# Stores with the channels outermost, issued by ScalarE, a compact copy of every fourth position, and interleaved products

### Which function is being tuned?

```python
# x: (32, 64, 1024) f32, cond: (32, 128), four layers, C = 64, K = 3
def _layer(x, style, w, b, mw, mb, typ):
    s = style @ mw.T + mb
    weight = SCALE * w * s[:, None, :, None]
    demod = lax.rsqrt(jnp.sum(weight * weight, axis=(2, 3)) + EPS)
    weight = weight * demod[:, :, None, None]
    if typ == 'same':
        out = jax.vmap(_conv_same)(x, weight) + b[None, :, None]
    elif typ == 'upsample':
        out = jax.vmap(_conv_up)(x, weight.transpose(0, 2, 1, 3)) + b[None, :, None]
        out = _blur(out, 2.0 * blur_k, (1, 1))
    elif typ == 'downsample':
        xb = _blur(x, blur_k, (2, 2))
        out = jax.vmap(_conv_down)(xb, weight) + b[None, :, None]
    return out

out = x
for i, typ in enumerate(('same', 'upsample', 'same', 'downsample')):
    out = _layer(out, style, weights[i], biases[i], mod_w[i], mod_b[i], typ)
return x + out
```

### Which lines change?

The store of one half of the partitions (64 channels of two samples) takes the place of the store of two samples from all 128 partitions; ScalarE issues it, one quad later in its program, and the last quad's stores are one sample each. ScalarE copies every fourth position of x to a compact tile x3, from which a2 reads. The products bc2, bc1 and bc3 write their two halves to even and odd columns of the bank, s_sb and e_sb have the same order, and ot is written with a stride of two instead of two runs with a stride of four.

```diff
         dx_sb = bufs(sb, "dx_sb", 2, [P, 2, 2, NI])
+        x3 = sb("x3", [P, 2, NI])
         A_sb = bufs(sb, "A_sb", 2, [P, 2, K, C])
...
         t_sb = bufs(sb, "t_sb", 2, [P, 2, NQ])
-        s_sb = sb("s_sb", [P, 2, 2, NQ])
-        e_sb = sb("e_sb", [P, 2, 2, 2, NQ])
+        s_sb = sb("s_sb", [P, 2, NQ, 2])
+        e_sb = sb("e_sb", [P, 2, 2, NQ, 2])
         ot = bufs(sb, "ot", NO_T, [P, 2, L])
...
         dx_made = sem("dx_made")
+        x3_made = sem("x3_made")
         a2_done = sem("a2_done")
...
             def load(q, j):
-                wait(sp, a2_done, q - NX + 1)
+                wait(sp, x3_made, q - NX + 1)
                 wait(sp, d_made, q - NX + 1)
...
                     .then_inc(x_loaded[q % NX], 16)
-
-            def store(q, i):
-                sp.wait_ge(y02_made, 2 * q + i + 1)
-                sp.wait_ge(y13_made, 2 * q + i + 1)
-                sp.wait_ge(edge_put, q + 1)
-                b = 4 * q + i
-                sp.dma_start(out[b:b + 3:2], ot[q % NO_T][:, i]).then_inc(stored[q % NO_T], 16)
             for q in range(2):
...
                         load(q + 3, j)
-                for r in (range(LATE + 1) if q == LATE else range(q, q + 1) if q > LATE else ()):
-                    for i in range(2):
-                        store(r, i)
             for s in range(NO_T):
-                sp.wait_ge(stored[s], 32 * len(range(s, QUADS, NO_T)))
+                n = len(range(s, QUADS, NO_T))
+                sp.wait_ge(stored[s], 32 * n + (32 if s == (QUADS - 1) % NO_T else 0))
         @block.tensor
...
                 ins.then_inc(T_done, 1)
-            def part(q, bank, c0, blocks, moving):
+            def part(q, bank, blocks, moving):
                 for n, blk in enumerate(blocks):
...
                         for j in range(2):
-                            ins = pe.matmul(bank[j * C:(j + 1) * C, i, c0:c0 + NQ], Tw[q % NW][rows, blk, j, :],
+                            ins = pe.matmul(bank[j * C:(j + 1) * C, i], Tw[q % NW][rows, blk, j, :],
                                             moving(rows, j, n), start=(n == 0), stop=(n == len(blocks) - 1),
...
                 return ins
+            def parity(bank, h):
+                return bank[:, :, h::2]
+
+            def half(bank, h):
+                return bank[:, :, h * NQ:(h + 1) * NQ]
+
             def product_a2(q):
...
                 pe.wait_ge(T_sums, 3 * (q + 1))
-                pe.wait_ge(x_loaded[q % NX], 32 * (q // NX + 1))
                 wait(pe, y02_made, 2 * q)
-                a = xin[q % NX]
-                part(q, bank, 0, (B_SS, B_SS + 1, 0),
-                     lambda rows, j, n: a[rows, j, 3 + 4 * n:3 + 4 * n + 4 * NQ - 3:4]).then_inc(a2_done, 1)
+                pe.wait_ge(x3_made, q + 1)
+                part(q, bank[:, :, 0:NQ], (B_SS, B_SS + 1, 0), lambda rows, j, n: x3[rows, j, n:n + NQ]).then_inc(a2_done, 1)
             def product_bc2(q):
...
                 a = dx_sb[q % 2]
-                part(q, bank, 0, (B_S, B_S + 2, 0), lambda rows, j, n: a[rows, j, 0, n:n + NQ])
-                part(q, bank, NQ, (B_S + 1, B_S + 3), lambda rows, j, n: a[rows, j, 1, n:n + NQ]).then_inc(bc2_done, 1)
+                part(q, parity(bank, 0), (B_S, B_S + 2, 0), lambda rows, j, n: a[rows, j, 0, n:n + NQ])
+                part(q, parity(bank, 1), (B_S + 1, B_S + 3), lambda rows, j, n: a[rows, j, 1, n:n + NQ]).then_inc(bc2_done, 1)
             def product_a13(q):
...
                     return lambda rows, j, n: d_sb[rows, j, of, 1 + 2 * n:1 + 2 * n + 2 * NQ - 1:2]
-                part(q, bank, 0, (B_U, B_U + 2, 0), odd(0))
-                part(q, bank, NQ, (B_U + 1, B_U + 3), odd(1)).then_inc(a13_done, 1)
+                part(q, half(bank, 0), (B_U, B_U + 2, 0), odd(0))
+                part(q, half(bank, 1), (B_U + 1, B_U + 3), odd(1)).then_inc(a13_done, 1)
             def product_bc1(q):
...
                 pe.wait_ge(s_made, 2 * (q + 1))
-                part(q, bank, 0, (8, 4, 0), lambda rows, j, n: dd_sb[rows, j, 0, 0, n:n + NQ])
-                part(q, bank, NQ, (6, 2), lambda rows, j, n: dd_sb[rows, j, 0, 1, n:n + NQ]).then_inc(bc1_done, 1)
+                part(q, parity(bank, 0), (8, 4, 0), lambda rows, j, n: dd_sb[rows, j, 0, 0, n:n + NQ])
+                part(q, parity(bank, 1), (6, 2), lambda rows, j, n: dd_sb[rows, j, 0, 1, n:n + NQ]).then_inc(bc1_done, 1)
             def product_bc3(q):
...
                 pe.wait_ge(e_made, 4 * (q + 1))
-                part(q, bank, 0, (7, 3), lambda rows, j, n: dd_sb[rows, j, 1, 0, n:n + NQ])
-                part(q, bank, NQ, (5, 1), lambda rows, j, n: dd_sb[rows, j, 1, 1, n:n + NQ]).then_inc(bc3_done, 1)
+                part(q, parity(bank, 0), (7, 3), lambda rows, j, n: dd_sb[rows, j, 1, 0, n:n + NQ])
+                part(q, parity(bank, 1), (5, 1), lambda rows, j, n: dd_sb[rows, j, 1, 1, n:n + NQ]).then_inc(bc3_done, 1)
             p_e = p_h[:, 0]
...
                                    scale=pcol(W_S0, 2 * q + j)).then_inc(T_evac, 1)
+            def make_x3(q):
+
+                act.wait_ge(padded, NX)
+                act.wait_ge(x_loaded[q % NX], 32 * (q // NX + 1))
+                wait(act, a2_done, q)
+                act.activation(x3[:], view(xin[q % NX][:], 3, ((XW, 2), (4, NI))), ACT.Copy).then_inc(x3_made, 1)
+
             def evac_t(q):
...
                                    scale=pcol(W_D3, 2 * q + i)).then_inc(t_made, 1)
+
+            def store(q, j):
+                act.wait_ge(y02_made, 2 * q + 2)
+                act.wait_ge(y13_made, 2 * q + 2)
+                act.wait_ge(edge_put, q + 1)
+                b = 4 * q + 2 * j
+                act.dma_start(out[b:b + 2].rearrange("i c l -> c i l"), ot[q % NO_T][j * C:(j + 1) * C])\
+                    .then_inc(stored[q % NO_T], 16)
+
+            def store_sample(q, i, j):
+                act.wait_ge(y02_made, 2 * q + i + 1)
+                act.wait_ge(y13_made, 2 * q + i + 1)
+                act.wait_ge(edge_put, q + 1)
+                act.dma_start(out[4 * q + 2 * j + i], ot[q % NO_T][j * C:(j + 1) * C, i]).then_inc(stored[q % NO_T], 16)
             act.wait_ge(put["FT"], 1)
...
             evac_T(0)
+            make_x3(0)
             evac_H(1)
...
                     evac_H(q + 1)
+                for r in (range(LATE + 1) if q == LATE + 1 else range(q - 1, q) if q > LATE + 1 else ()):
+                    for j in range(2):
+                        store(r, j)
                 if q + 1 < QUADS:
+                    make_x3(q + 1)
                     evac_T(q + 1)
...
                     make_A(q + 3)
+            for i in range(2):
+                for j in range(2):
+                    store_sample(QUADS - 1, i, j)
         @block.vector
...
                     dve.wait_ge(t_made, 2 * q + i + 1)
-                    dve.scalar_tensor_tensor(out=s_sb[:, i], in0=p_c[(q + 1) % 2][:, i].rearrange("p (h n) -> p h n", h=2),
+                    dve.scalar_tensor_tensor(out=s_sb[:, i], in0=p_c[(q + 1) % 2][:, i].rearrange("p (n h) -> p n h", h=2),
                                              scalar=pcol(W_D3, 2 * q + i),
-                                             in1=t_sb[q % 2][:, i].unsqueeze(1).to_broadcast([P, 2, NQ]),
+                                             in1=t_sb[q % 2][:, i].unsqueeze(2).to_broadcast([P, NQ, 2]),
                                              op0=ALU.mult, op1=ALU.add).then_inc(s_made, 1)
...
                         dve.scalar_tensor_tensor(out=e_sb[:, i, w],
-                                                 in0=p_c[q % 2][:, i, w * NQ:(w + 1) * NQ].unsqueeze(1).to_broadcast([P, 2, NQ]),
+                                                 in0=p_c[q % 2][:, i, w * NQ:(w + 1) * NQ].unsqueeze(2)
+                                                 .to_broadcast([P, NQ, 2]),
                                                  scalar=pcol(W_D3, 2 * q + i), in1=s_sb[:, i],
...
                 wait(dve, stored[q % NO_T], 32 * (q // NO_T))
-                n = NQ - 2
+                n = 2 * NQ - 4
                 for i in range(2):
                     dve.wait_ge(e_made, 4 * q + 2 * i + par + 1)
-                    o = ot[q % NO_T][:, i]
-                    dve.scalar_tensor_tensor(out=view(o, 4 + par, ((2, 2), (4, n))),
-                                             in0=bank[:, i].rearrange("p (h n) -> p h n", h=2)[:, :, 1:1 + n],
-                                             scalar=pcol(W_D3, 2 * q + i), in1=e_sb[:, i, par, :, 1:1 + n],
+                    dve.scalar_tensor_tensor(out=ot[q % NO_T][:, i, 4 + par:4 + par + 2 * n - 1:2], in0=bank[:, i, 2:2 + n],
+                                             scalar=pcol(W_D3, 2 * q + i),
+                                             in1=e_sb[:, i, par].rearrange("p n h -> p (n h)")[:, 2:2 + n],
                                              op0=ALU.mult, op1=ALU.add).then_inc(signal, 1)
```

### Where does the old version spend its time?

The page is one execution under the profiler, slowest core; times in us unless marked ns, Lnnn a source line. Parts: engine busy times, 40 slices in busy tenths (PEclk is TensorE's granted clock), DMA queues, the critical chain, the costliest instruction groups (busy, mean ns, idle before and its releaser), DMA issues.

```text
span 242.4 us, 5841 instructions
## 1 busy us (share of the span) xinstructions
PE 160.7 (66%) x2585; PEld 113.4 (47%) x2585; DVE 131.9 (54%) x185; ACT 48.8 (20%) x110; POOL 74.5 (31%) x101
## 2 busy tenths in 40 slices
PE   8979889999999999999999801996970000000000
PEld 5649555666657768867878601873540000000000
DVE  8996483696499696694793992039982000000000
ACT  2335323041223242333323100320100000000000
POOL 7664330834459540730600088018000000000000
PEclk9758999999999999999999975899996555555555
DMA  6770004014005111111152115111111111111111
GB/s 182 232 189 3 0 3 176 0 21 160 3 0 190 54 55 55 55 55 53 57 173 89 53 55 201 58 55 53 55 53 53 53 53 53 53 53 53 53 53 44
DMA packets 9144, 17.62 MB, mean 73 GB/s; under 512 B 4480, under 2 KB 5024, under 8 KB 9120
## 3 DMA queue, kind: packets, MB, share of 16 engines
q1 hardware_dynamic: 9056, 17.24, 19.8%
q10 hardware_dynamic: 64, 0.02, 0.0%
HBM read 8.87 MB, written 8.39 MB: 71 GB/s over the span
## 4 chain that ended last, share of the span: by engine, by line
PE 42%; DVE 12%; SPq 9%; issue 7%; POOL 2%; DMA 1%; ACT 1%; POOLq 1%; DVEq 0%
PE p_c L520 24%; PE p_h L505 5%; PE p_k L487 5%; SPq L365 5%; SPq L357 4%; DVE ot L902 3%; PE p_k L470 2%; DVE e_sb L890 2%; DMA xin<-in_x_dram 1%; DVE pvec L776 1%; POOL dx_sb L225 1%; DVE cid L780 1%; PE p_h L591 1%; POOLq L46 1%; PE p_h L584 1%
## 5 line engine op out<-in xcount | busy, mean ns | idle before, releaser
L520 PE MATMUL p_c<-dd_sb,Tw 64*64 64x256 f32 x576 | 34.5, 377 | 1.4 <-DVE e_sb L890 1.4
L902 DVE SCALAR_TENSOR_TENSOR ot<-p_c,pvec,e_sb 128x508 f32<-128x508 f32 x32 | 34.4, 1175 | 1.7 <-PE p_c L520 1.5
L890 DVE SCALAR_TENSOR_TENSOR e_sb<-p_c,pvec,s_sb 128x512 f32<-128x512 f32 x32 | 21.8, 743 | 21.9 <-PE p_c L520 21.9
L520 PE MATMUL p_c<-xin,Tw 64*64 64x256 f32 x192 | 23.6, 632 | 15.1 <-POOL Tw L217 13.6
L225 POOL TENSOR_TENSOR dx_sb<-xin 128x1032 f32<-128x1032 f32 x8 | 19.0, 2378 | 34.9 <-issue 32.6
L520 PEld LDWEIGHTS p_c<-dd_sb,Tw 64*64 64x64 f32 x576 | 23.9, 132 | 9.0 <-DVE e_sb L890 2.3
L487 PE MATMUL p_k<-R_sb,F_st 64*64 64x192 f32 (+1 forms) x576 | 22.0, 300 | 0.7 <-ACT Tw L709 0.7
L487 PEld LDWEIGHTS p_k<-R_sb,F_st 64*64 64x64 f32 x576 | 20.3, 135 | 4.0 <-issue 3.9
L879 DVE SCALAR_TENSOR_TENSOR s_sb<-p_c,pvec,t_sb 128x512 f32<-128x512 f32 x16 | 11.3, 745 | 18.9 <-PE p_c L520 18.8
L871 DVE TENSOR_TENSOR dd_sb<-d_sb 128x2064 f32<-128x2064 f32 x8 | 20.4, 2548 | 0.3
L520 PEld LDWEIGHTS p_c<-xin,Tw 64*64 64x64 f32 x192 | 8.2, 152 | 26.0 <-POOL Tw L217 14.6
(11 more groups left out here) (139 smaller groups left out, 171.7 us busy)
## 6 DMA issues: line engine op xcount, KB each, us to landing
xin<-in_x_dram SPq DMA_DIRECT2D x16, 512.0 KB, 5.3
out_dram<-ot SPq DMA_DIRECT2D x16, 512.0 KB
wn<-in_L_cond_weights_dram SPq DMA_DIRECT2D x1, 192.0 KB, 3.4
mwn<-in_L_cond_mod_w_dram SPq DMA_DIRECT2D x1, 128.0 KB, 2.3
xe<-in_x_dram SPq DMA_DIRECT2D x2, 64.0 KB, 10.3
cn<-in_cond_dram ACTq DMA_DIRECT2D x1, 16.0 KB, 2.1
bn<-in_L_cond_mod_b_dram ACTq DMA_DIRECT2D x1, 1.0 KB
bn<-in_L_cond_biases_dram ACTq DMA_DIRECT2D x1, 1.0 KB
```

What stands on the lines that cost most here:

```text
L520: ins = pe.matmul(bank[j * C:(j + 1) * C, i, c0:c0 + NQ], Tw[q % NW][rows, blk, j, :], moving(rows, j, n), start=(n == 0), stop=(n == len( ...
L890: dve.scalar_tensor_tensor(out=e_sb[:, i, w], in0=p_c[q % 2][:, i, w * NQ:(w + 1) * NQ].unsqueeze(1).to_broadcast([P, 2, NQ]), scalar=pcol ...
L902: dve.scalar_tensor_tensor(out=view(o, 4 + par, ((2, 2), (4, n))), in0=bank[:, i].rearrange("p (h n) -> p h n", h=2)[:, :, 1:1 + n], scala ...
```

### How fast was the old version?

| | before |
|---|---|
| time, median of 3 runs | 245.08 us (244.25 to 245.46) |
| profiled execution, time | 244.21 us |
| profiled execution, span | 242.4 us |
| PE busy | 160.7 us (66%) |
| DVE busy | 131.9 us (54%) |
| POOL busy | 74.5 us (31%) |
| ACT busy | 48.8 us (20%) |
| read from and written to HBM | 8.87 MB and 8.39 MB |

### Faster or slower?

Run time went down by 30.6%.

The changed kernel takes 170.18 us (median of 4 runs, 169.34 to 170.41) where the kernel before took 245.01 us in the same comparison: a ratio of 0.694 (95% interval 0.691 to 0.697). The forecast was 167 us with a range of 159 to 181. The profiled execution took 169.34 us, with a span of 167.5 us against 242.4.

A forecast was written before the change was run, and what follows sets the result against it. The prediction took the kernel before to end on its stores, with PE nearly full: 242.4 - 54 - 13.5 - 12 = 163, plus 2 from span to time and 2 for new gaps, gives 167 us, range 159 to 181.

The forecast's parts named there:

- Of the 59 us behind the last output tile about 5 remain.: Stores after the last output tile: channels outermost spread them over the engines and hide them behind the products, minus 54 us.
- The backlog of stores held up SyncE and so the loads; with stores on ScalarE's queue PE's 13.5 us of waiting go.: Loads queued behind SyncE's stores left PE idle 12.05 and about 1.6 us; stores on ScalarE's queue end that, minus 13.5 us.
- The compact first product takes 1.45 us in place of 3.04 and PE is nearly full: minus 12.: First product of each quad: 24 compact matmuls take 1.45 us, not 3.04; over eight quads, minus 12 us.
- The output's cheaper write only relieves VectorE.: VectorE's write of the output tile: the smaller stride only relieves that engine, with no term in the sum.
- ScalarE's copy and issues fit its 3.28 us of idle time in a quad.: ScalarE before Tw's evacuation: the copy of x and the store issues fit 3.28 us of idle time, adding nothing.
- allowance of 2 us for new gaps: Whole kernel after the change: plus 2 us in the sum for new gaps.
- The step from span to time: From the profiled span to the measured time: plus 2 us in the sum.
- The strongest way to slower: New stores still run at 53 GB/s, start some 5 us later and block ScalarE's evacuations: 250 us; slower had chance 0.03.

### Why was the prediction right, and where its sum was off?

The main cause of the measured 245.0 to 170.2 us is the order of the store's dimensions. With the samples outermost the stores ran at 52 to 53 GB/s and a DMA share of 0.13, two sixteenths; with the 64 channels outermost stores alone moved 227 GB/s at a share of 0.97, and a store of 512 KB lands in 5.7 to 5.8 us. That edit alone, put into the kernel before with SyncE still issuing, took 180.16 us: 64.7 of the 74.8 us. The Trainium skill, page "DMA: Bandwidth & Descriptors", section "Why a DMA increments its semaphore by 16 and not by 1", says that the slowest dimension larger than 1 sets how many engines a DMA uses, as the largest number up to 16 that divides it on both sides; that makes 2 and 16, and the trace agrees with its shares of 0.13 before and 0.97 with the new shape.

Step by step, each told in short:

- **Of the 59 us behind the last output tile about 5 remain.** Right. 5.7 us remain, minus 53.3.
- **The backlog of stores held up SyncE and so the loads; with stores on ScalarE's queue PE's 13.5 us of waiting go.** The amount was right, 13.65 us, but the reason given was not. The waiting also went with the new shape on SyncE's own queue, where PE waited under 0.7 us ahead of those two quads. And with the former shape on ScalarE's queue ScalarE itself stood 38.49 us in the issues and PE waited for its filters; the kernel ended on the stores again and took 254.3 us. What mattered was that the queue drains, not whose it is. The amount came out because the new shape was part of the same change.
- **The compact first product takes 1.45 us in place of 3.04 and PE is nearly full: minus 12.** Right in mechanism and nearly in size. The product takes 1.47 to 1.53 us, and with the strided read put back alone the kernel took 180.54 us, so it is worth 10.4 us.
- **The output's cheaper write only relieves VectorE.** Probably not quite so. Quads with the strided first product took 16.8 us with the new output order and 17.1 to 17.6 us with the old one, in which PE waited up to 0.6 us for the output tile. These two kernels also differ in who issues the stores, so these 0.3 to 0.8 us a quad are a comparison and no isolated result. The store's shape (64.7 us) and the compact product (10.4 us) already make up the whole 74.8 us, so the output order and ScalarE's issues, with the loss of the next point, come to about nothing together.
- **ScalarE's copy and issues fit its 3.28 us of idle time in a quad.** This step failed. The copy, 1.2 us, and two stores a quad fit, at 0.60 us each. But in the fourth quad the program issues the six stores of three quads in a row, which took 9.3 us, the filters came late, and the quad took 20.08 us in place of 15.36. With these stores spread over two quads the kernel took 164.64 us, 5.5 less.

The sum was 167 us against 170.18. Its allowance of 2 us for new gaps stood where 4.7 us were lost. The step from span to time was 1.8 us in the profiled execution (169.34 - 167.5), near the 2 us allowed; the median of the runs lies another 0.8 us above that execution. The strongest way to slower, 250 us if the stores stayed at 53 GB/s and blocked ScalarE, did not come about, but it was priced well: the changed kernel with the former shape took 254.3 us. There the first store was issued 13.3 us later than before, in place of the 5 us supposed.

### What carries over to other kernels?

When a kernel ends on transfers, look at the DMA share beside the GB/s: here 0.13 at 53 GB/s pointed to few engines, not to a full memory, and putting a long dimension outermost on both sides mended it (0.97 at 227 GB/s) where another queue did not. An engine that issues DMAs between its other work should issue few at a time: of six issues in a row the last four took 1.46 to 2.05 us each in place of 0.6. A backlog is better spread over its gaps than sent at once, which was worth 5.5 us here. In a stretch that PE fills, look at a matmul's read pattern as well as at the number of matmuls: 24 of them took 2.96 us with every fourth position and 1.5 us with a compact copy.

### What did the runs show of the hardware?

- In these traces an issue seems to be paced by the drain of the queue once two such stores are ahead of it. Of six stores in a row with the new shape two took 0.71 and 0.62 us to issue and the others 1.46 to 2.05 us, near the time in which 512 KB move at the 249 to 322 GB/s of those slices (1.6 to 2.1 us, worked out from the two numbers). With the former shape one issue took 11.39 us before the change, near 512 KB at 53 GB/s (9.9 us, worked out from the two numbers). This is read from rows; no run varied the depth.
- Matmuls that write every second column of the bank took as long as those that write it densely: the products on dd_sb 377 ns and those on dx_sb 376 ns, before and after. The Trainium skill, page "SBUF — State Buffer", section "Door 1: The DMA port swizzle", says that any non-contiguous access to PSUM slows matmuls significantly; these rows differ, and the measurement decides for this stride. VectorE's instruction that writes e_sb now reads each element of a dense bank twice in a row, in place of the whole row twice, and kept its 743 to 744 ns.
- Reading every fourth f32 element cost a matmul of 256 columns 632 ns where every element cost 377 and every second one 386. The same section says that SBUF is read in lines of 16 bytes, that consecutive accesses to one line run at full bandwidth, and that each access that crosses to a new line costs; with steps of 16 and of 8 bytes the trace agrees. VectorE's output at a step of 8 bytes took 769 ns, in place of 1175 ns for two runs at a step of 16. These are the lines of the page before:

```profile
L520 PE MATMUL p_c<-dd_sb,Tw 64*64 64x256 f32 x576 | 34.5, 377 | 1.4 <-DVE e_sb L890 1.4
L902 DVE SCALAR_TENSOR_TENSOR ot<-p_c,pvec,e_sb 128x508 f32<-128x508 f32 x32 | 34.4, 1175 | 1.7 <-PE p_c L520 1.5
...
L520 PE MATMUL p_c<-xin,Tw 64*64 64x256 f32 x192 | 23.6, 632 | 15.1 <-POOL Tw L217 13.6
...
L520 PE MATMUL p_c<-d_sb,Tw 64*64 64x256 f32 x320 | 19.8, 386 | 0.0
```
